# A feed-forward whose activations go from three bf16 parts to two float32r parts

## The edit

The activations of the second layer's feed-forward are split into two parts of type float32r (4 bytes) instead of three of bf16. ACT makes the high part by a copy, DVE the low part as the float32 value less the high part; POOL's remainder and DVE's two casts go. The weights stay exact and are widened from bf16 to float32r copies by POOL, one of twelve chunks in each step of the last attention unit. The buffers are laid out anew. The low part of tile 0's input is made after the statistics of tile 3 instead of in between.

```
+HL = 2
...
-                        for part in range(PARTS):
+                        for part in range(HL):
                             mm = pe.matmul(ps[:, bank + m, :],
-                                           gu1[:, k, m * HID1 + P * c:m * HID1 + P * (c + 1)],
+                                           gu1r[k][:, m * HID1 + P * c:m * HID1 + P * (c + 1)],
                                            hp[:, part, n % 2, k, :],
...
-                                for part in range(PARTS):
-                                    mm = pe.matmul(o, gp[n % 2][:, part, c, tok], wp1[:, c, :],
+                                for part in range(HL):
+                                    mm = pe.matmul(o, gp[n % 2][part][:, c, tok], wp1r[:, c, :],
...
+            def hidden_high(n):
+                s = S[1]
+                act.wait_ge(s["f_hT"], CH * (n + 1))
...
+                act.activation(hp[:, 0, n % 2], hT[:, n % 2], ACT.Copy).then_inc(s["hp_hi"], 1)
+
+            def gated_high(m):
+                s = S[1]
+                n, c = m // C1, m % C1
+                act.wait_ge(s["gmul"], gate_use(1, n, c) + 1)
...
+                act.activation(gp[n % 2][0][:, c, :], hh[:, m % 2, :], ACT.Copy).then_inc(s["g_hi"], 1)
...
                         if m >= 1:
+                            gated_high(m - 1)
                             square(m - 1)
                         if c == TURN_IN_AT + 1 and n + 1 < NTILE:
                             features(L, "f", n + 1, 2)
+                            hidden_high(n + 1)
...
-                    dve.tensor_copy(hp[:, 0, n % 2], hT[:, n % 2]).then_inc(s["hp_hi"], 1)
-
-                def hidden_low_parts(n):
-                    dve.wait_ge(s["hp_rest"], n + 1)
-                    own.step(dve.tensor_copy(hp[:, 1, n % 2], hr))
-                    dve.tensor_tensor(hp[:, 2, n % 2], hr, hp[:, 1, n % 2], ALU.subtract).then_inc(s["hp_ready"], 1)
+                def hidden_low(n):
+                    dve.wait_ge(s["hp_hi"], n + 1)
+                    dve.tensor_tensor(hp[:, 1, n % 2], hT[:, n % 2], hp[:, 0, n % 2].bitcast(F32),
+                                      ALU.subtract).then_inc(s["hp_ready"], 1)
...
-                    if L and n == EARLY:
-                        hidden_low_parts(0)
+                    if L and n == NTILE - 1:
+                        hidden_low(0)
...
-                    def low_parts(m):
-                        g = gp[m // C1 % 2][:, :, m % C1, :]
-                        dve.wait_ge(s["g_rest"], m + 1)
-                        own.step(dve.tensor_copy(g[:, 1, :], gr[:, m % 2, :]))
-                        dve.tensor_tensor(g[:, 2, :], gr[:, m % 2, :], g[:, 1, :], ALU.subtract).then_inc(s["g_parts"], 1)
+                    def gated_low(m):
+                        high, low = gp[m // C1 % 2]
+                        dve.wait_ge(s["g_hi"], m + 1)
+                        dve.tensor_tensor(low[:, m % C1, :], hh[:, m % 2, :], high[:, m % C1, :].bitcast(F32),
+                                          ALU.subtract).then_inc(s["g_parts"], 1)
...
-                            dve.tensor_copy(gp[n % 2][:, 0, c, :], hh[:, m_ % 2, :]).then_inc(s["g_hi"], 1)
...
+            def widen(i):
+
+                to = gu1r[i // 4][:, TILE * (i % 4):TILE * (i % 4 + 1)] if i < 8 else \
+                    wp1r[:, 2 * (i - 8):2 * (i - 7), :].rearrange("p c n -> p (c n)")
+                pool.tensor_copy(to, tern_chunk(i)).then_inc(w_wide, 1)
+
             def attend(L, unit, first=False, last=False):
                 s = S[L]
                 for k in range(NSTEP):
+                    if L and last:
+                        widen(k)
...
-                            pool.tensor_tensor(gr[:, m_ % 2, :], hh[:, m_ % 2, :], gp[n % 2][:, 0, c, :],
-                                               ALU.subtract).then_inc(s["g_rest"], 1)
```

More of the change, by code:

```diff
@@ L7 @@
 F32 = mybir.dt.float32
+F32R = mybir.dt.float32r
 BF16 = mybir.dt.bfloat16
@@ L205, in carve, with arena, over @@
             return v.rearrange(pattern, **{names[i]: shape[i] for i in range(1, len(shape))})
+        def arena(name, words):
+            at = (nc.sbuf_base + 31) // 32 * 32
+            return at, sb(name, [P, words])
+        def over(name, at, shape):
+            return nc.alloc_sbuf_tensor_at(name, [P] + shape, F32R, offset=at)
+        attn_at, attn_a = arena("attn_a", NT * D)
+        vall_at, vall_a = arena("vall_a", NT * D)
+        qs_at, qs_a = arena("qs_a", 8192)
+        ks_at, ks_a = arena("ks_a", 8192)
+        shared_at, shared = arena("shared", 8192)
         xres = sb("xres", [P, NT, D])
@@ L226, in adaln_two_layers @@
         wp1 = sb("wp1", [P, C1, D], BF16)
-        attn_a = sb("attn_a", [P, NT * D])
-        vall_a = sb("vall_a", [P, NT * D])
         attn = carve(attn_a, 0, [NT, D], F32)
@@ L232, in adaln_two_layers @@
         vbuf = sb("vbuf", [P, 2 * KT, GROUP, 2 * DK])
-        qs_a = sb("qs_a", [P, 8192])
-        ks_a = sb("ks_a", [P, 8192])
-        shared = sb("shared", [P, 8192])
         accs = sb("accs", [P, QH, TILE])
@@ L274, in adaln_two_layers @@
         sl = carve(shared, 24576, [2, TILE], F32)
[L276 to L280, removed]
+        gp = [[over(f"gp{n}{part}", at, [C1, TILE]) for part, at in enumerate(pair)]
+              for n, pair in enumerate(((vall_at, ks_at), (shared_at, attn_at)))]
+        hp = over("hp", qs_at, [HL, 2, CH, TILE])
+        gu1r = [over(f"gu1r{k}", at + 24576, [2 * HID1]) for k, at in enumerate((qs_at, ks_at))]
+        wp1r = over("wp1r", shared_at + 24576, [C1, D])
+        hh = carve(qs_a, 16384, [2, TILE], F32)
         sq = carve(qs_a, 20480, [2, TILE], F32)
-        ss = carve(qs_a, 24576, [2, TILE], F32)
-        yt = carve(qs_a, 28672, [KT, D], F32)
+        ss = carve(ks_a, 16384, [2, TILE], F32)
+        yt = carve(ks_a, 20480, [KT, D], F32)
+        sl1 = carve(shared, 16384, [2, TILE], F32)
         rms = sb("rms", [P, 4, KT])
@@ L302, in adaln_two_layers @@
         w_conv = sem("w_conv")
+        w_wide = sem("w_wide")
         t_cast, t_abs, t_sum, t_scale, t_above, t_done = (sem(n) for n in (
@@ L310, in adaln_two_layers @@
                       "ld mr0 mr1 mx_mm mx_red mc sx ex dg pv vb ac rcs "
-                      "o_tr o_hT y_mm y_add f_xn f_tr f_hT hp_hi hp_rest hp_ready gu_mm sil gmul "
-                      "g_hi g_rest g_parts sqs ssum d_mm d_add d_t").split():
+                      "o_tr o_hT y_mm y_add f_xn f_tr f_hT hp_hi hp_ready gu_mm sil gmul "
+                      "g_hi g_parts sqs ssum d_mm d_add d_t").split():
                 names[n] = sem(f"{n}_{L}")
@@ L677, in gate_up @@
                             continue
-                        for part in range(PARTS):
+                        for part in range(HL):
                             mm = pe.matmul(ps[:, bank + m, :],
-                                           gu1[:, k, m * HID1 + P * c:m * HID1 + P * (c + 1)],
+                                           gu1r[k][:, m * HID1 + P * c:m * HID1 + P * (c + 1)],
                                            hp[:, part, n % 2, k, :],
-                                           start=(k == 0 and part == 0), stop=(k == CH - 1 and part == PARTS - 1))
+                                           start=(k == 0 and part == 0), stop=(k == CH - 1 and part == HL - 1))
                 mm.then_inc(s["gu_mm"], 1)
@@ L716, in down @@
                             for c in range(C1):
-                                for part in range(PARTS):
-                                    mm = pe.matmul(o, gp[n % 2][:, part, c, tok], wp1[:, c, :],
+                                for part in range(HL):
+                                    mm = pe.matmul(o, gp[n % 2][part][:, c, tok], wp1r[:, c, :],
                                                    start=(c == 0 and part == 0),
-                                                   stop=(c == C1 - 1 and part == PARTS - 1))
+                                                   stop=(c == C1 - 1 and part == HL - 1))
                     mm.then_inc(s["d_mm"], 1)
@@ L764, in _ @@
                     pe.wait_ge(w_conv, 1)
+                else:
+                    pe.wait_ge(w_wide, TERN)
                 for n in range(NTILE):
@@ L877, in copy_out @@
                 act.activation(accs[:, half, :], ps[:, 0, :], ACT.Copy).then_inc(s["ac"], 1)
+            def hidden_high(n):
+                s = S[1]
+                act.wait_ge(s["f_hT"], CH * (n + 1))
+                if n >= 2:
+                    act.wait_ge(s["gu_mm"], gate_use(1, n - 2, C1 - 1) + 1)
+                act.activation(hp[:, 0, n % 2], hT[:, n % 2], ACT.Copy).then_inc(s["hp_hi"], 1)
[3 more added lines that the diff above has]
+                act.wait_ge(s["gmul"], gate_use(1, n, c) + 1)
+                if c == 0 and n >= 2:
+                    act.wait_ge(s["d_mm"], 2 * (n - 1))
+                act.activation(gp[n % 2][0][:, c, :], hh[:, m % 2, :], ACT.Copy).then_inc(s["g_hi"], 1)
             def silus(L, n):
```

(45 more changed lines are left out.)

## The program it belongs to

```
def _L1_ffn_ref(x, w_gate_up, w_proj):
    wq_gu = ternary_quant(w_gate_up)                # 2048 x 256, bf16 values
    gu = jnp.einsum('bsd,hd->bsh', x, wq_gu)        # x float32
    gate, up = jnp.split(gu, 2, axis=-1)            # 1024 each
    h = jax.nn.silu(gate) * up
    hn = rms_norm(h)
    wq_p = ternary_quant(w_proj)                    # 256 x 1024, bf16 values
    return jnp.einsum('bsh,dh->bsd', hn, wq_p)
```

## Where the time went without the edit

| | us |
|---|---|
| median of 3 runs (lowest to highest) | 1085.72 (1081.91 to 1085.98) |
| span of the profiled execution | 1085.0 |
| PE busy | 943.3 (87%) |
| DVE busy | 830.3 (77%) |
| ACT busy | 446.0 (41%) |
| POOL busy | 370.5 (34%) |
| first matmul of the second layer's gate and up, in that span | 895.2 |
| last matmul of its down projection, in that span | 1079.6 |

### Its profile

One profiled execution on the slowest core, in us unless ns is written; L12 is line 12 of the kernel. 1 busy time (PEld: TensorE's weight loads), 2 busy tenths in 40 slices (PEclk: granted clock), 3 DMA queues, 4 the chain that ended last, 5 costly groups with the idle time before them and its releaser, 6 DMA issues.

```text
span 1085.0 us, 18444 instructions
## 1 busy us (share of the span) xinstructions
PE 943.3 (87%) x5581; PEld 482.1 (44%) x5596; DVE 830.3 (77%) x1684; ACT 446.0 (41%) x642; POOL 370.5 (34%) x481
## 2 busy tenths in 40 slices
PE   6995999989999897898894799999999967879685
PEld 6562344434444443554462244444444443526254
DVE  5899888878885466536489988888888458886974
ACT  1330466656666442211222066666666632222220
POOL 5144122211222116356246112222111115664853
PEclk9996799999999898999997589999999988989997
DMA  7149533344400321000016221110010000000001
GB/s 276 39 101 187 84 44 46 42 51 60 60 2 2 98 111 39 0 1 1 0 37 135 48 38 38 38 31 22 24 37 1 2 1 1 1 20 1 19 2 39
DMA packets 43603, 48.26 MB, mean 44 GB/s; under 512 B 8080, under 2 KB 37904, under 8 KB 43280
## 3 DMA queue, kind: packets, MB, share of 16 engines
q1 hardware_dynamic: 43536, 47.35, 20.5%
HBM read 34.61 MB, written 12.32 MB: 43 GB/s over the span
## 4 chain that ended last, share of the span: by engine, by line
PE 25%; DVE 14%; issue 8%; POOL 4%; ACT 1%; DVEq 0%; POOLq 0%; ACTq 0%
PE ps L610 5%; PE ps L592 5%; PE ps L576 5%; DVE mraw L1058 4%; PE ps L718 2%; POOL qs_a L1465 1%; POOL qs_a L1455 1%; PE ps L679 1%; PE ps L656 1%; PE ps L581 1%; PE ps L510 1%; PE ps L525 1%; PE ps L713 1%; DVE shared L1025 1%; DVE shared L1300 1%
## 5 line engine op out<-in xcount | busy, mean ns | idle before, releaser
L1058 DVE TENSOR_REDUCE mraw<-ps 128x1 f32<-128x512 f32 (+3 forms) x608 | 369.0, 653 | 37.3 <-PE ps L581 19.8
L867 ACT ACTIVATE shared<-ps 128x1024 f32<-128x1024 f32 (+3 forms) x384 | 297.2, 811 | 177.8 <-PE ps L592 175.6
L576 PE MATMUL ps<-ks_a,qs_a 96*128 96x512 bf16 (+3 forms) x768 | 231.1, 350 | 35.0 <-DMA ks_a<-k_parts 20.9
L1376 POOL TENSOR_SCALAR_AFFINE_SELECT shared<-shared 128x256 f32<-128x256 f32 x256 | 102.8, 407 | 434.1 <-ACT shared L867 430.8
L592 PE MATMUL ps<-qs_a,ks_a 99*128 99x512 bf16 (+3 forms) x768 | 181.6, 330 | 4.3 <-issue 3.0
L610 PE MATMUL ps<-shared,vbuf 128*32 128x512 f32 (+3 forms) x1536 | 163.7, 499 | 0.4 <-POOL shared L1376 0.4
L576 PEld LDWEIGHTS ps<-ks_a,qs_a 96*128 96x128 bf16 x768 | 71.2, 100 | 194.8 <-DVE mraw L1058 122.2
L679 PE MATMUL ps<-qs_a,gu 128*128 128x512 bf16 x374 | 92.5, 404 | 26.6 <-DVE shared L1300 20.0
L675 PE MATMUL ps<-hT,qs_a 128*128 128x512 f32 x192 | 93.0, 635 | 12.7 <-DVE shared L1248 12.5
L592 PEld LDWEIGHTS ps<-qs_a,ks_a 99*128 99x128 bf16 x768 | 61.1, 98 | 70.0 <-ACT shared L867 41.2
L581 PE MATMUL ps<-causal,identb 128*128 128x128 bf16 x512 | 92.0, 232 | 0.0
(11 more groups left out here) (150 smaller groups left out, 1218.2 us busy)
## 6 DMA issues: line engine op xcount, KB each, us to landing
qs_a<-q_parts SPq DMA_DIRECT2D x96, 128.0 KB, 3.8
ks_a<-k_parts SPq DMA_DIRECT2D x48, 128.0 KB, 5.6
q_parts<-shared SPq DMA_DIRECT2D x16, 192.0 KB, 3.2
q_parts<-attn_a SPq DMA_DIRECT2D x16, 192.0 KB, 3.2
xres<-in_x SPq DMA_DIRECT2D x4, 512.0 KB, 13.5
ks_a<-in_guT SPq DMA_DIRECT2D x1, 2048.0 KB, 13.0
out<-xres SPq DMA_DIRECT2D x4, 512.0 KB, 2.9
attn_a<-in_wmod SPq DMA_DIRECT2D x1, 1536.0 KB, 7.4
```

The source lines that it names most:

```text
L576: mm = pe.matmul(ps[:, bank, n * j:n * (j + 1)], qs[0:M_ROW, slot, half, h, P * q:P * (q + 1)], ks[0:M_ROW, slot, 0 if L else h, at:at + n ...
L867: act.activation(prob[:, k % RING, 2 * pair:2 * pair + 2, 0:TILE - off], ps[:, 4 + 2 * pair:6 + 2 * pair, 0:TILE - off], ACT.Exp).then_inc ...
L1058: dve.tensor_reduce(mraw[:, int(kind == "tail"), heads[0]:heads[-1] + 1, half * KT + q], ps[:, bank, 0:m * len(heads)].rearrange("p (h k) ...
L1376: pool.affine_select(out=v, in_=v, compare_op=ALU.is_ge, fill=0.0, base=0, pattern=[[0, 2], [1, P]], channel_multiplier=-1).then_inc(s["dg ...
```

## A guess before measuring

PE and DVE together were taken to bound the second layer's feed-forward. 47 us of matmuls plus 5 in the last stretch, less 5 added and some 2 of new waits, gave 45 us off 1085.7: 1040 us, 1018 to 1066.

## Measured

The kernel now needs 5.2% less time.

| | before | after |
|---|---|---|
| median of 4 runs, us | 1084.14 (1081.91 to 1085.98) | 1027.74 (1023.01 to 1032.57) |
| profiled execution, span, us | 1085.0 | 1021.2 |

The ratio is 0.948, with a 95% interval of 0.944 to 0.952: 56.4 us less by the medians. The two profiled executions lie 63.8 us apart, because the one of after is the fastest of its four; 3.2 us of that had arisen before POOL's first widening copy, where nothing was changed.

A forecast was written before the change was run, and what follows sets the result against it.

The forecast's parts named there:

- the kernel becomes faster, by about 45 us: Whole kernel: 45 us off 1085.7, predicted 1040 us, 1018 to 1066; chance of faster 0.86.
- only a change that relieves both engines shortens the stage: Second layer's feed-forward: PE and DVE fill it together, busy 31.5 and 36.2 of 40 us, so both must be relieved.
- the matmuls which go are worth 47 us: PE, feed-forward: one matmul of three goes, 31.7 us in gate and up and about 16 in down.
- some 2 us of new waits appear: Feed-forward: with the engines close to each other, new waits take some 2 us off the gain.
- a float32r matmul streams as a bf16 one: PE, feed-forward: condition for the 47 us, that float32r matmuls run at the bf16 rate; no row showed one.
- The feared half rate: PE: float32r streams at half the bf16 rate, each remaining matmul costs twice, about 1120 us; chance of slower overall 0.11.
- the time of a float32 matmul: PE: matmuls at the 0.97 us of the first layer's float32 pair of records, near 1300 us; slower overall 0.11.
- the high part costs ACT a copy of about 0.63 us: ACT, feed-forward: it takes over a copy of about its square's 0.63 us, making about 1.9 us a piece.
- the last stretch loses 5 us: Last stretch, 32 us with PE busy for 14.6: it loses some of its chain of parts, about 5 us.
- 5 us are added ahead: Before the feed-forward: input's low part about 3 us later, POOL's twelve widening copies delay attention's end by about 2.

## Looking back

### Why the forecast was right, and where its sizes were wrong

**The main cause.** The split of the gated piece became short: DVE and POOL lost 57 and 48 us of work in the feed-forward's loop, and a piece there went from 3.31 to 1.84 us where no down projection lies beside it. With this short split and the rest of the change, but as many matmuls on PE as before (the low part's product made twice), the kernel took 1051.8 us, 33.9 less than the 1085.7 of the kernel before beside it. With two thirds of the matmuls alone, and the old split, it took 1067.8, 17.9 less. Together they give 56.4 us. So the gain is about two thirds the chain of parts on DVE and POOL and one third the matmuls: 33.9 and 17.9 us each alone, 40.0 and 24.1 where the other is made already. The short chain needs POOL's part of it too: with a little more than the old remainder's work put back on POOL alone, the changed kernel took 1060.7 us, and only 24 of the 56 us were left.

**That the kernel becomes faster, by about 45 us: right, and 11 us too small.** The forecast gave 1040 us, in 1018 to 1066; 1027.7 was measured.

**That only a change that relieves both engines shortens the stage: wrong.** It was read from DVE and PE both being busy for most of it. Each relief alone shortened it, by 17.9 and 33.9 us. In the trace before, the loop (from the first gate-and-up matmul to the last SiLU) of 158.6 us held 131.3 us of busy time and 27.3 of waits, mostly for DVE's product. When the chain was shortened alone, PE filled 129.4 of 130.9 us. When the matmuls were taken alone, PE's busy time fell by 32.4 us and its waits rose by 18.3, to 45.5, so only 14.2 us of the loop went.

**That the matmuls which go are worth 47 us: mis-sized.** PE's busy time fell by 40.5 us, 27.8 in gate and up and 12.7 in down, because the mean of a matmul rose a little, from 0.247 to 0.253 us in gate and up and to 0.133 in down (34.1 / 256, beside 46.8 / 384 = 0.122). As time of the kernel, the third product was worth 17.9 us with the old split and 24.1 with the short one (1051.8 against 1027.7).

**That some 2 us of new waits appear: wrong in sign.** PE's idle time in the loop fell from 27.3 to 12.9 us. Against the forecast that is 16 us, more than the missing 11; the matmuls' smaller worth took 6.5 of it back. The forecast used the saved casts of DVE only to show that DVE would not bind, and gave POOL's remainder no price. With a subtraction of 1.56 us a piece put back on POOL (the remainder had taken 1.31), which nobody waits for, the changed kernel took 1060.7 us, 33 more. POOL is then busy for 3 us a piece and sets the pace: in one round it worked for 26.5 us without a wait, and PE's matmul for the norm, ahead of the down projection, waits for its last sum of squares, 16.7 us in all. DVE's low part rose from 0.99 to 1.27 us, but DVE has time to spare there, 55.2 us of waits for ACT. Two more buffers, by which ACT no longer waits for that sum, left the time at 1061.9, as POOL's work stayed the same. The prices of single steps, 33 us here and 6 for the high part below, need not add up to the 34 of the chain: each was measured with the rest in place.

**That a float32r matmul streams as a bf16 one: right for 512 columns, nearly for 256.** At full clock 40 matmuls of 512 columns took 9.32 us after, 0.233 each, and 39 in bf16 took 8.99 before, 0.231. For 256 columns 64 took 7.92 us, 0.124, beside 96 in 10.64, 0.111, before. A weight load took 0.188 us beside 0.095 to 0.098, twice as long. Loads were under way for 7.24 of 9.32 us in gate and up and for 7.76 of 7.76 in down, so in down they may be what costs the difference; this was not tried. The feared half rate did not occur, nor the time of a float32 matmul, which in the first layer took 0.90 us at full clock (four in 3.60). The Trainium skill, page FP8 and Floating Point Precision, section TensorE Precision Notes, says that true FP32 takes four passes and that a reduced precision reads the 4-byte value and truncates it; the measured factor of 3.9 between 0.90 and 0.233 us fits four passes against one. No run here shows the truncation.

**That the high part costs ACT a copy of about 0.63 us: right,** it took 0.625. With the cast that makes the gated piece's high part back on DVE the median rose to 1034.1 us, 6 us, which is hardly clear of the spread; PE's waits for the product rose from 8.4 to 14.7 us.

**That the last stretch loses 5 us: too small.** From the last SiLU to the end it went from 31.3 to 21.4 us: PE's wait for the parts of the last pieces fell from 12.0 to 5.0 us, and the last down projection has 64 matmuls instead of 96, with PE busy for 11.0 us instead of 13.9.

**That 5 us are added ahead: too large.** From the end of attention to the first matmul the way grew from 21.6 to 23.3 us, where the late low part was expected to cost 3. POOL's twelve widening copies (0.61 us each) were expected to cost 2; the stretch that holds them, between the same two copies of ACT, took 47.3 us, and 47.2 before.

### What to carry to other kernels

Where two engines are both busy for 80 to 90% of a stage, ask for each what happens if it alone is relieved: does its freed time shorten the stage, or does it become a wait for the other? Sum the waits of the engine that sets the end as a term of their own, since a shorter chain gives them back beside the work it removes; here they were 14 us of the loop. Work on an engine that is "only" 60% busy (POOL, 94.7 of 158.6 us) can still stand ahead of what the others wait for: price it by its place in that engine's order and by its sum in a round, not by its share of the stage.

### What the runs showed of the hardware

DVE's subtraction of two operands in the core's memory took 0.68 us while POOL was idle and up to 1.8 while POOL worked there. Two places of the timeline of the kernel with POOL's added subtraction:

```profile
922.61 0.68 DVE L1299 TENSOR_TENSOR gp<-qs_a,gp 128x512 fp32r<-128x512 f32 x1
...
932.50 1.30 POOL L1488 TENSOR_TENSOR w<-w 128x512 f32<-128x512 f32 x1 [0.99 <-ACT gp L909]
932.65 1.70 DVE L1299 TENSOR_TENSOR gp<-qs_a,gp 128x512 fp32r<-128x512 f32 x1
```

The second began 0.15 us after POOL's and ended 0.55 after it, as if most of it had waited. POOL's added subtraction was not steady either, from 1.27 to 2.25 us. DVE's product, with one operand in PSUM, took 0.67 to 0.69 us in both kernels whatever POOL did. The Trainium skill, page SBUF — State Buffer, section Who interferes with whom, states this: a DVE instruction with two SBUF inputs contends with a GpSimd instruction that reads SBUF, and the later one blocks fully. The traces agree, with 0.68 against 1.70 us.

In the kernel with two thirds of the matmuls and the old split, PE waited 0.92, 1.05 and 2.00 us for DVE's product, and then its granted clock fell from 1.00 to 0.50, the lower of the two levels, 1.2 instead of 2.4 GHz. It stayed there through a wait of 5.4 us, and the fourteen matmuls of 512 columns behind it took 0.42 us each instead of 0.231. Over the loop the mean clock was 0.85 in that kernel, where PE was idle for 45.5 us, 0.92 before the change with 27.3, 0.97 after it with 12.9, and 0.99 with three products and the short split, where it was idle for 1.5. So idle time of PE went along with a lower clock, and the matmuls behind it took longer: the mean of 512 columns was 0.271 us in the first of these and 0.247 in the second, both in bf16, 0.253 in the third and 0.236 in the fourth, both in float32r. So idle time cost PE more than its own length.
